# Half a hidden chunk packed into one product, operations reordered in the attention slot, and TensorE given early work

### What is the reference?

```python
x = _layernorm(x + _L0_attn_ref(x, ...))   # WKV: k, v, r from x mixed with the token before; out = (sigmoid(r) * wkv) Wo
x = _layernorm(x + _L0_ffn_ref(x, ...))    # top 2 of 8 experts: silu(x Wg) * (x Wu), then Wd
x = _layernorm(x + _L1_attn_ref(x, ...))   # elu(q)+1, elu(k)+1; (q (k^T v)) / (q sum k), then Wo3
x = _layernorm(x + _L1_ffn_ref(x, ...))

def _quantize(w):
    gamma = jnp.mean(jnp.abs(w))
    return jnp.clip(jnp.round(w / (gamma + EPS)), -1.0, 1.0)
# w1, w2: 704 x 256; w3: 256 x 704
x1, x2 = _bitlinear(x, w1), _bitlinear(x, w2)
return _bitlinear(jax.nn.sigmoid(x1) * x2, w3)
```

### Which lines change?

The last chunk is half a chunk: its 64 columns of W1 and its 64 of W2 now lie side by side in one set of 128 columns of `w1q`, so one product gives both halves, in a bank of its own. Its hidden values go to partitions 64 to 127, and the low part of them to partitions 0 to 63 of the same tile as the high part; the last rows of W3 are loaded twice, so that one product a token tile multiplies both parts. The last piece is thereby split into a half piece (chunk 5) and a last piece (chunk 4), each with its own tanh, gate product and split, and the waits count four pieces. On VectorE `keys` stands between the two halves of the combination, the combined rows' statistics stand behind `queries`, `mask_kv` ahead of `queries`, and the last low parts ahead of the attention residual. On ScalarE the first `f_high` stands ahead of a normalisation. At the start `Wk` is asked for first, the vectors on ScalarE's queue, and TensorE multiplies a tile of ones nine times. The fills of zeros are gone; the sum over W3 takes two reductions, and the second weight's rounding two operations a chunk.

```diff
+LEFT = HID % P
+PIECES = 4
+HALF_PIECE, LAST_PIECE = 2, 3
...
     if p == 1:
         return 2, 3
-    return (0, 1) if p == 2 and b == B - 1 else (5, 6)
+    if p == HALF_PIECE:
+        return (4 if b == B - 1 else 2,)
+    return (0, 1) if p == LAST_PIECE and b == B - 1 else (5, 6)
...
+            sp.dma_start(raw_kvr[:, 0, :, :], chunked(Wk)).then_inc(in_kvr[0], 16)
             sp.dma_start(xs[0][:, :, 1:], xT_v[0]).then_inc(in_xsb[0], 16)
-            sp.dma_start(vec[:, :, :], vecs).then_inc(in_vec, 16)
-            for j, w in enumerate((Wk, Wv, Wr)):
+            for j, w in ((1, Wv), (2, Wr)):
...
+                    for p0 in (0, LEFT):
+                        sp.dma_start(raw3[p0:p0 + LEFT, last, :], W3[last * P:HID, :]).then_inc(in_w3, 16)
...
+            pe.wait_ge(cleared, 1)
+            for i in range(WARM):
+                pe.matmul(bank[7][:, 0:P], ones[:, :], ones[:, :], start=True, stop=True)
...
-                past(pe, fx_ok, NPAIR * b + p - 1)
-                if b == B - 1 and p == 2:
+                if p < HALF_PIECE:
+                    past(pe, fx_ok, PIECES * b)
+                if p == HALF_PIECE and b < B - 1:
+                    pe.wait_ge(fx_ok, PIECES * b + 2)
+                if p == LAST_PIECE and b < B - 1:
+                    pe.wait_ge(fx_ok, PIECES * b + 1)
+                if p == LAST_PIECE and b == B - 1:
                     pe.wait_ge(r_ok[2], B)
                     pe.wait_ge(an_ok, B)
+                chunks = {HALF_PIECE: (NF - 1,), LAST_PIECE: (NF - 2,)}.get(p, (2 * p, 2 * p + 1))
                 for w, dst in zip((w1q, w2q), ternary_banks(b, p)):
-                    for i in range(2):
-                        cols = chunk(2 * p + i)
-                        last = product(halves(dst)[:, i, :], [(w[:, k, cols], xx[:, k, :]) for k in range(KC)
+                    for i, f in enumerate(chunks):
+                        last = product(halves(dst)[:, i, :], [(w[:, k, chunk(f)], xx[:, k, :]) for k in range(KC)
                                                       for xx in (x3_hi, x3_lo)])
                 last.then_inc(f_mm, 1)
 
             def ternary_out(b, p):
...
             def ternary_out(b, p):
-                n = NPAIR * b + p
-                pe.wait_ge(fl_ok, n + 1)
                 if p == 0:
                     past(pe, r_ok[3], b)
-                for i in range(2):
-                    f = 2 * p + i
-                    for t in range(NT):
-                        for q, l in enumerate((fh, fl)):
-                            last = pe.matmul(halves(7)[:, t, :], l[:, n % 2, i, chunk(t)], w3q[:, f, :],
-                                             start=f == 0 and t == 0 and q == 0, stop=f == NF - 1 and q == 1,
-                                             skip_group_check=True)
+                groups = [(PIECES * b + p + 1, [(2 * p, 0, (fh, fl)), (2 * p + 1, 1, (fh, fl))])] if p < NPAIR - 1 else [
+                    (PIECES * b + HALF_PIECE + 1, [(NF - 1, 1, (fh,))]),
+                    (PIECES * b + LAST_PIECE + 1, [(NF - 2, 0, (fh, fl))])]
+                for low_at, parts in groups:
+                    pe.wait_ge(fl_ok, low_at)
+                    for f, i, lefts in parts:
+                        for t in range(NT):
+                            for q, l in enumerate(lefts):
+                                last = pe.matmul(halves(7)[:, t, :], l[:, p % 2, i, chunk(t)], w3q[:, f, :],
+                                                 start=f == 0 and t == 0 and q == 0, stop=f == NF - 2 and q == 1,
+                                                 skip_group_check=True)
                 last.then_inc(w3_ok, 1)
 
             def keys_values(s):
...
                     turn_x3(b)
-                    for p in range(NPAIR):
+                    for p in range(PIECES):
                         ternary(b, p)
...
-                    ternary(b, 2)
+                    ternary(b, HALF_PIECE)
+                    ternary(b, LAST_PIECE)
...
+            act.dma_start(vec[:, :, :], vecs).then_inc(in_vec, 16)
...
             def tanh_half(b, p):
-                n = NPAIR * b + p
-                act.wait_ge(f_mm, n + 1)
-                past(act, fl_ok, n - 1)
-                act.activation(fb[n % 2][:, :, :], halves(ternary_banks(b, p)[0]), ACT.Tanh, scale=0.5).then_inc(th_ok, 1)
+                act.wait_ge(f_mm, PIECES * b + p + 1)
+                past(act, fl_ok, PIECES * b + (0, -2, 1, 1)[p])
+                src = halves(ternary_banks(b, p)[0])
+                dst, gate_in = {
+                    HALF_PIECE: (fb[0][LEFT:P, 1, :], src[0:LEFT, 0, :]),
+                    LAST_PIECE: (fb[0][:, 0, :], src[:, 0, :]),
+                }.get(p, (fb[p % 2][:, :, :], src))
+                act.activation(dst, gate_in, ACT.Tanh, scale=0.5).then_inc(th_ok, 1)
 
             def f_high(b, p):
-                n = NPAIR * b + p
-                act.wait_ge(fx_ok, n + 1)
-                past(act, w3_ok, n - 1)
-                copy(fh[:, n % 2, :, :], fb[n % 2][:, :, :]).then_inc(fh_ok, 1)
+                act.wait_ge(fx_ok, PIECES * b + p + 1)
+                past(act, w3_ok, NPAIR * b + (0, -1, 1, 1)[p])
+                dst, src = {
+                    HALF_PIECE: (fh[LEFT:P, 0, 1, :], fb[0][LEFT:P, 1, :]),
+                    LAST_PIECE: (fh[:, 0, 0, :], fb[0][:, 0, :]),
+                }.get(p, (fh[:, p % 2, :, :], fb[p % 2][:, :, :]))
+                copy(dst, src).then_inc(fh_ok, 1)
 
...
                     tanh_half(s - 1, 0)
+                if ffn:
+                    f_high(s - 1, 0)
                 if 1 <= s < B - 1:
                     normalise(1, x2[(s + 1) % 2], x2[(s + 1) % 2], s + 2)
                 if ffn:
-                    f_high(s - 1, 0)
                     tanh_half(s - 1, 1)
...
-                    tanh_half(s - 1, 2)
-                    f_high(s - 1, 2)
+                    tanh_half(s - 1, HALF_PIECE)
+                    tanh_half(s - 1, LAST_PIECE)
+                    f_high(s - 1, HALF_PIECE)
+                    f_high(s - 1, LAST_PIECE)
...
+                    for parts, n in ((slice(0, LEFT), NF), (slice(LEFT, P), NF - 1)):
+                        last = dve.tensor_reduce(wsum[parts, 2:3], raw3[parts, 0:n, :], mybir.AxisListType.XY, ALU.add,
+                                                 apply_absolute_value=True)
+                    last.then_inc(wsum_ok, 1)
...
+                    whole = HID - LEFT
+                    parts = ([(w1q[:, k, 0:HID], slice(0, HID))] if j == 0 else
+                             [(w2q[:, k, :], slice(0, whole)), (w1q[:, k, HID:], slice(whole, HID))])
+                    for dst, cols in parts:
+                        last = dve.scalar_tensor_tensor(dst, raw12[:, j, k, cols], thr[:, 0, j:j + 1], below[:, cols],
+                                                        ALU.is_gt, ALU.subtract)
+                    last.then_inc(quant_ok, 1)
...
             def gate_times(b, p):
-                n = NPAIR * b + p
-                dve.wait_ge(th_ok, n + 1)
-                dve.scalar_tensor_tensor(fb[n % 2][:, :, :], fb[n % 2][:, :, :], 1.0, halves(ternary_banks(b, p)[1]),
-                                         ALU.add, ALU.mult).then_inc(fx_ok, 1)
+                dve.wait_ge(th_ok, PIECES * b + p + 1)
+                other = halves(ternary_banks(b, p)[-1])
+                f, times = {
+                    HALF_PIECE: (fb[0][LEFT:P, 1, :], other[LEFT:P, 0, :]),
+                    LAST_PIECE: (fb[0][:, 0, :], other[:, 0, :]),
+                }.get(p, (fb[p % 2][:, :, :], other))
+                dve.scalar_tensor_tensor(f, f, 1.0, times, ALU.add, ALU.mult).then_inc(fx_ok, 1)
 
             def f_low(b, p):
-                n = NPAIR * b + p
-                dve.wait_ge(fh_ok, n + 1)
-                dve.tensor_tensor(fl[:, n % 2, :, :], fb[n % 2][:, :, :], fh[:, n % 2, :, :].bitcast(F32),
-                                  ALU.subtract).then_inc(fl_ok, 1)
+                dve.wait_ge(fh_ok, PIECES * b + p + 1)
+                low, whole, high = {
+                    HALF_PIECE: (fh[0:LEFT, 0, 1, :], fb[0][LEFT:P, 1, :], fh[LEFT:P, 0, 1, :]),
+                    LAST_PIECE: (fl[:, 0, 0, :], fb[0][:, 0, :], fh[:, 0, 0, :]),
+                }.get(p, (fl[:, p % 2, :, :], fb[p % 2][:, :, :], fh[:, p % 2, :, :]))
+                dve.tensor_tensor(low, whole, high.bitcast(F32), ALU.subtract).then_inc(fl_ok, 1)
...
+                ahead = 1 <= s < B - 1
                 if s >= 2:
                     block_out(s - 2)
-                if 1 <= s < B - 1:
-                    combined(s + 1)
+                if ahead:
+                    combine(s + 1, 0)
                 if attn:
                     keys(s)
+                if ahead:
+                    combine(s + 1, 1)
                 if ffn:
                     x3_low(s - 1)
                 if attn:
                     query_limits(s)
+                    mask_kv(s)
                     queries(s)
```

(54 more changed lines are left out.)

### Where does the old version spend its time?

How to read it: one execution, slowest core, us unless ns; L and a number is a source line. 1 busy time by engine, 2 the same in 40 slices (tenths; PEclk the granted TensorE clock), 3 DMA queues, 4 the chain that set the end, 5 groups by cost and what they waited for, 6 DMA issues and landing times.

```text
span 418.6 us, 7345 instructions
## 1 busy us (share of the span) xinstructions
PE 378.5 (90%) x2264; PEld 330.7 (79%) x2264; DVE 288.5 (69%) x756; ACT 205.2 (49%) x419; POOL 129.7 (31%) x228
## 2 busy tenths in 40 slices
PE   3999999999868999999999867999999999999781
PEld 3888888888747877777776757988999999999680
DVE  4697899999984554896453256686868686866531
ACT  3372785568554333355344414545546363646341
POOL 2002166445635500030310377152617131311111
PEclk9999999999978999999999969999999999999886
DMA  6444973421123457533521222101111000000000
GB/s 215 151 167 160 141 191 92 139 76 52 38 76 114 151 178 218 160 104 99 155 74 52 66 78 66 32 28 50 38 39 50 28 27 2 25 2 27 0 27 26
DMA packets 28487, 35.70 MB, mean 85 GB/s; under 512 B 3681, under 2 KB 25633, under 8 KB 28193
## 3 DMA queue, kind: packets, MB, share of 16 engines
q1 hardware_dynamic: 19760, 21.72, 18.3%
q0 software_dynamic: 3072, 8.39, 6.2%
q10 hardware_dynamic: 5616, 5.11, 3.5%
HBM read 22.76 MB, written 12.45 MB: 84 GB/s over the span
## 4 chain that ended last, share of the span: by engine, by line
PE 51%; DVE 25%; ACT 10%; issue 6%; POOL 5%; DMA 1%; SPq 0%; ACTq 0%; POOLq 0%; DVEq 0%
PE bank L394 20%; PE bank L537 11%; PE bank L558 8%; PE bank L664 4%; DVE st L1019 3%; POOL nm L1537 2%; PE bank L719 2%; PE bank L517 2%; PE bank L547 2%; PE bank L404 2%; DVE arena L1080 2%; DVE arena L1444 2%; DVE arena L1083 2%; DVE fl L1415 2%; POOL rs L1534 2%
## 5 line engine op out<-in xcount | busy, mean ns | idle before, releaser
L394 PE MATMUL bank<-arena 128*128 128x256 f32 (+2 forms) x576 | 119.4, 363 | 7.7 <-ACT arena L794 6.4
L394 PEld LDWEIGHTS bank<-arena 128*128 128x128 f32 x576 | 101.8, 194 | 21.5 <-issue 6.4
L780 ACT ACTIVATE arena<-bank 128x256 f32<-128x256 f32 (+1 forms) x118 | 45.4, 423 | 47.3 <-PE bank L558 27.7
L1532 POOL TENSOR_TENSOR ve<-mv,eps 128x2 f32<-128x2 f32 x32 | 7.2, 224 | 157.7 <-DVE mv L1023 157.6
L537 PE MATMUL bank<-gu,arena 128*128 x156 | 54.0, 469 | 0.0
L785 ACT ACTIVATE arena<-arena,nm,rs 128x256 f32<-128x256 f32 x48 | 26.2, 595 | 38.2 <-POOL nm L1537 38.0
L558 PE MATMUL bank<-dn,arena 96*128 x156 | 40.9, 384 | 2.8 <-DVE arena L1234 2.8
L1602 POOL DMA_INDIRECT arena<-yg,ypos x32 | 31.2, 976 | 38.9 <-DMA yg<-arena 30.5
L1234 DVE COPY arena<-bank 96x256 f32<-96x256 f32 x39 | 16.3, 419 | 35.0 <-PE bank L547 34.9
L1574 POOL DMA_INDIRECT xg<-x,pos x32 | 34.3, 1073 | 14.7 <-DVE pos L1143 7.4
L558 PEld LDWEIGHTS bank<-dn,arena 96*128 96x128 f32 x156 | 28.8, 190 | 12.2 <-issue 3.9
(11 more groups left out here) (211 smaller groups left out, 855.5 us busy)
## 6 DMA issues: line engine op xcount, KB each, us to landing
arena<-xg SPq DMA_DIRECT2D x39, 128.0 KB, 2.2
yg<-arena ACTq DMA_DIRECT2D x39, 128.0 KB, 1.7
arena<-in_xT SPq DMA_DIRECT2D x8, 256.0 KB, 3.0
x<-in_x SPq DMA_DIRECT2D x8, 256.0 KB, 4.4
out<-arena SPq DMA_DIRECT2D x8, 256.0 KB, 2.1
gu<-in_w_gate SPq DMA_DIRECT2D x1, 1408.0 KB, 7.9
gu<-in_w_up SPq DMA_DIRECT2D x1, 1408.0 KB, 7.7
dn<-in_w_down SPq DMA_DIRECT2D x11, 128.0 KB, 6.1
```

The lines of the kernel that those rows point to most:

```text
L394: last = pe.matmul(dst, l, r, start=i == 0, stop=i == len(pairs) - 1)
L780: return act.activation(dst, src, ACT.Copy)
```

### What were the times without the change?

| | |
|---|---|
| time, median of 3 runs | 421.94 us (420.12 to 422.45) |
| profiled execution, own time | 420.34 us |
| its span | 418.6 us |
| TensorE busy (PE) | 378.5 us, 90% |
| VectorE busy (DVE) | 288.5 us, 69% |
| ScalarE busy (ACT) | 205.2 us, 49% |
| GpSimd busy (POOL) | 129.7 us, 31% |
| chain that ended last | PE 51%, DVE 25%, ACT 10%, issue 6%, POOL 5% |

### What did the forecast say?

The prediction took a chain alternating between TensorE and VectorE to bound third-stage slots, and VectorE what follows the start. Slots 6.6, seventh and tail 1.3, start 3, less 0.3 gave 10.6: 411.3 us from 421.94, 8 in 10 between 407 and 416.

### Faster or slower?

New time over old: 0.9763, so faster.

The kernel after takes 411.62 us (median of 4 runs, 410.94 to 412.73) for 422.19 us before (4 runs, 420.12 to 422.72). The ratio is 0.9763, with a 95% interval of 0.9736 to 0.9791: faster by 10.6 us. The profiled execution of before, at 420.34 us, lies at the low end of its runs and that of after, at 412.73 us, at the high end of its own, so the two spans differ by only 7.9 us (418.6 and 410.7).

The account below looks back on a forecast made before the run.

Parts of the forecast that it names:

- Six products of 0.127 us, all on the chain: Third stage: four matmuls fewer in the last ternary piece, two in the last output product, saving 0.8 us a slot.
- Low parts ahead of the residual, so that the next residual starts 1.4 us earlier: Third stage, slot's end: TensorE need not wait for low parts after the attention's output product; next residual 1.4 us earlier.
- Keys, mask and statistics ahead of the attention cost zero to 0.3 us: Third stage: keys wait less, but moved statistics precede the first gate product and division; zero to 0.3 us lost.
- the strongest way to the other side: Moved statistics and added operations delay VectorE 2 us a slot, twelve in six; warming brings nothing: 424 us; slower 0.04.
- So a slot keeps about 1.1 us, 6.6 in six: Third stage: net gain of about 1.1 us a slot after the added short operations, 6.6 us over six slots.
- The seventh slot and the tail: End of the third stage: the seventh slot and the tail together gain about 1.3 us.
- Some 3 us at the start, since VectorE bounds what follows: Start: TensorE warming and weights asked for first bring the first key projection, which VectorE awaits, some 3 us earlier.
- 0.3 us for a second reduction over W3: Third weight's sum: two reductions in place of one may cost 0.3 us.
- The sum: Whole kernel: 6.6 + 1.3 + 3 - 0.3 = 10.6 us gained, about 411.3 us from 421.94.

### Why was the prediction right in its time, and where its steps missed?

**The main cause.** The gain comes mainly from the third stage. A slot, the time from one attention residual to the next, fell there from 20.07 to 19.20 us where GpSimd issues no gather in it. Kernels with a part of the change each split this. With the new start and the last piece cut into two short ones with six products fewer, in the old order, a slot took 19.48 us. With the low parts of the two short pieces also ahead of the attention residual it took 18.74, and with the moves ahead of the attention as well (keys between the halves of the combination, its statistics behind the queries, the mask ahead of the queries, the first high part ahead of a normalisation), which is the whole change, 19.20. So the packing gave 0.59 us a slot, the place of the low parts 0.74, and the other moves took 0.46 back. With the low parts set behind the residual again the changed kernel took 417.16 us instead of 411.62, 5.5 of the 10.6 us gained. With the four ternary products put back it took 416.95 us, 5.3 more: a slot without a gather lost 0.49 us, which is the products' own time, and one with a gather a further 0.7, whose cause is open. The new start alone made the kernel before 2.3 us faster (419.90 for 422.17).

The whole new order without the packing made the kernel before slower, 424.83 us for 422.17, with slots of 20.33 us without a gather. There the residual came 0.64 us later after the last gate product, since it waits for the low part of a whole piece, 2.6 us after the piece's last product; but the next residual followed it 0.9 us sooner (1.67 us for 2.59), so that wait alone does not make the loss. With the packing the low parts take 0.42 us each and end about 0.15 us before the attention's output is there. The place of the low parts was not run by itself without the packing. If the other moves cost there what they cost in the packed kernels, 0.46 to 0.50 us a slot, then by estimate it was worth 0.20 to 0.24 us there. The packing in the old order, with the new start, took 418.91 us, about 1 us less than the new start alone, which the intervals do not separate: its slots with a gather were 0.5 to 0.9 us longer than those without.

**Six products of 0.127 us, all on the chain.** The prediction put 0.8 us a slot for them. This step missed. With the four ternary products put back a slot took 19.69 us for 19.20, so these four count, at 0.12 us each. The two products saved in the last output product are no longer on the chain of the kernel after: from the attention residual it goes through the statistics, GpSimd and ScalarE to the keys, and TensorE's last output product runs beside that.

**Low parts ahead of the residual, so that the next residual starts 1.4 us earlier.** The mechanism was right, and this step carries the largest part of a slot's gain, but the size was too high. The next residual followed the attention residual by 1.68 us for 2.59, 0.9 us earlier. With the low parts set back it followed by 2.46, and the slot took 19.98 us for 19.20: the step by itself is worth 0.78 us a slot. The prediction did not name the condition that the runs point to, that with short pieces the low parts are done by the time the attention's output is.

**Keys, mask and statistics ahead of the attention cost zero to 0.3 us.** The direction was right, the size low: with these moves undone a slot without a gather took 18.74 us, so they cost 0.46 us there. In slots with a gather no cost was seen (19.2 to 19.6 us without them, 19.2 with them), as the slots without the moves have the delay of the last section, and the whole kernel was no faster without them, 412.50 us. So much came of the strongest way to the other side, which had the moved statistics and the additional operations at 2 us a slot and the warming of TensorE at nothing.

**So a slot keeps about 1.1 us, 6.6 in six.** This term was mis-sized. Five slots gained 0.87 us each, 4.35 us in the two traces; the other, the first with a feed-forward, gained nothing (21.10 and 21.09 us between its residuals). The seventh slot and the tail, put at 1.3 us, gained 2.1: 0.7 between the last two attention residuals (17.23 and 16.52) and 1.4 from there to the end (29.37 and 27.96). Part of the 1.4 is chance: the same stretch took 28.91 us with only the start changed, with the code of before there, and 26.92 with a single reduction over W3, with the code of after. With 0.5 us ahead of the first residual that makes the third stage's 7.0 us.

**Some 3 us at the start, since VectorE bounds what follows.** By the traces the first recurrence operation came 3.4 us earlier (10.91 for 14.34): the key projection started 1.2 us earlier (5.18 for 6.40) and took 4.28 us for 6.48 until ScalarE read it. The start alone made the kernel 2.3 us faster by medians (ratio 0.9936, 0.9904 to 0.9968), so the term was mis-sized by less than a microsecond. Part of the 3.4 us was chance: a kernel whose start is that of before had its first recurrence operation at 12.79 us.
**0.3 us for a second reduction over W3.** With one reduction, which counts the last 64 rows twice and so gives another threshold, the kernel took 411.37 us for 411.62, so no cost was shown.

**The sum.** 10.6 us was forecast and measured, and that both agree so closely is luck, as errors offset each other. The six slots gave 4.35 us for 6.6, the seventh and the tail 2.1 for 1.3, the start 2.3 for 3, and the second reduction cost nothing for 0.3; the 0.5 us ahead of the first residual was not forecast. That makes 9.3 us. The other 1.3 us no run assigns. The two traces alone would have given 7.9 us, for the experts' stage took 129.4 us in the trace of before and 131.4 to 133.8 in the eight other traces, among them one with unchanged code up to there. The rest up to the 10.6 us of the medians lies in how the profiled executions fell among the runs (420.34 for a median of 422.19, and 412.73 for 411.62).

### What carries over to other kernels?

Where an engine works in order, an operation that is moved ahead of another holds that one up until it is done, and brings forward what needs it. Here, made short enough to be done by the time the other could begin, the move was worth 0.74 to 0.78 us a slot; with the long operation the other waited 0.64 us longer, and by the estimate above 0.20 to 0.24 us of the gain were left. Take a bundle of moves apart before judging it: this one held a move that gained 0.7 us a slot and others that lost 0.5. A single trace per kernel is no measure of a stage that varies by 2 us from run to run: compare the medians, and the traces stretch by stage.

### What did the runs show that was not expected?

In some traces the slots with a gather were longer than those without, and in the chain the time stood between a piece's products on TensorE and its tanh on ScalarE. The kernel of before with only the start changed has the lines below, for the second piece of a slot with a gather and of one without (start us, us, what):

```profile
324.33 2.46 PE bank L394 x16
...
344.95 1.92 PE bank L394 x16
```

The records of the single products show the same pace in both, about 0.12 us apart, and the engines around them stood where they stood in the trace of before, which has no such delay. It made three of the gather slots of that kernel 0.5 to 0.6 us longer, three of both kernels with packing and the old order ahead of the attention 0.5 to 0.9 (in the longest of them 0.3 us were lost ahead of the query limits), those with the four products put back 0.7 and those with the order alone 0.4 to 1.1. In the traces of before, of after, of the one with a single reduction and of the one with the low parts set back such slots were not longer. No slot without a gather had it. Its cause stays open, also whether the moves ahead of the attention spare the packed kernel from it: the two packed kernels without them have it, but so has one with them, the one with the four products put back. If runs of before other than the profiled one have it, part of the change's gain over the median lies there, which was not shown; in the trace with only the start changed it came to 1.7 us in all.
